# A decoder block on one core: the order of calls of all engines made anew, late inputs queued into later steps, two banks for the first maxima pass, result rows laid out for 2 KB reads

## The chip, the core and the metric

The kernel runs on one core of a Trainium2 chip. The core has five engines, each with its own instruction stream: TensorE (PE, with its weight loads shown apart as PEld), VectorE (DVE), ScalarE (ACT), GpSimd (POOL) and SyncE (SP, which issues most of the DMA transfers). They meet only at semaphores. The metric is the device time of one execution in microseconds, as a median over runs.

## The reference

A pre-norm decoder block on 16 batches of 256 tokens of width 128 (float32), with a context of 1601 rows for each batch:

```python
x = x + attn(layernorm(x))            # 16 heads of 8; scores masked by multiplication, softmax over all 256 keys
x = x + xattn(layernorm(x), ctx)      # one head of 128; q = x W^T + b, keys = values = ctx rows
x = x + ffn(layernorm(x))             # 8 experts (128 -> 256 -> 128), top 2 of softmax + bias, and one shared expert

att = softmax((q @ k.T / sqrt(8)) * tril(ones, -1))
scores = softmax(q @ ctx.T);  out = scores @ ctx
h = silu(x @ w1.T) * (x @ w3.T);  y_e = h @ w2.T          # y = sum over the two chosen e, times softmax weight
```

## The kernel before

A batch b is the unit of the first part. Batches run through a pipeline of five stages, and every engine has a function `step(i)`, called for i from -3 to 21, in which the calls of the stages are written out in the order in which the engine is to run them. Inside, f, g, j, k, l are i + 1, i - 1, i - 2, i - 3, i - 4: one step works on up to five batches. There is no scheduler; what stands in `step` is the order of the engine's queue.

Self-attention. `query_key` projects a batch; ACT and POOL split the result into three bfloat16 parts (`split_cast`, `split_rest`); SP writes the parts to memory (`write_parts`) and reads them back stacked (`load_stack`, halves 0 and 1), so that a contraction over 48 rows gives float32 accuracy. PE then runs twelve `scores(i, u)` (L674 to L706). Each does two things at once: the scores of batch i, queries down the partitions (L696, with the mask added by L704 or L706), whose maxima DVE takes (`alpha_max`, L1273 and L1277), and the scores of batch i - 1, keys down the partitions (L699), which ACT exponentiates (`p_exp`, L1172) and POOL masks (`masked`, L1585). There is one PSUM bank for each of the two:

```python
alpha_bank, gamma_bank = ps[:, A_BANK, :], ps[:, G_BANK, :]
after(pe, "alpha_max", 12 * b + u)      # DVE has read unit u - 1
after(pe, "p_exp", 12 * old + u)        # ACT has read unit u - 1
```

When all maxima of a batch are known, DVE rounds them up (`negative_maxima`), PE transposes them (`maxima_T`, L723), ACT copies them (mT, L1145), and SP sends them (`write_maxima`, L620) to three rows below the stacked queries; the next step's scores 0 wait for that. The values follow as `values` (L736, L739), `out_T`, and the sums of heads on DVE.

Cross attention runs two steps later: SP loads the context transposed (`load_infoT`, 128 x 1601 elements) and as rows (`load_info`, half 0 with 128 x 896 elements, half 1 with 128 x 640 and 65 x 128); PE has `cross_scores` (L916), `cross_transposes` (L936) and `cross_values` (L954), four of each.

The router comes last. PE transposes the second and third normalisation (`norms_T`, L802 and L807). The third needs POOL's `deviation3` (L1493 to L1499) and ACT's `xn` (L1022). Then `gate_logits`, ACT's exponential (`gate_exp`), DVE's `choices` and `places`, and POOL's `send_rows` (L1610), four indirect transfers that put the batch's rows, sorted by expert, into memory.

After the last step comes the experts' part. Four groups of 512 tokens of the shared expert (L243, L254) run first, then 18 pairs of sorted blocks (L292 to L314), whose rows POOL sends home by indirect transfers (`sorted_home`, L507), then the other four groups, then DVE adds the routed rows to each group (`add_back`, L451, two for each of eight groups), and SP writes the output (L662). A shared group needs its tokens split into a high part on ACT (`shared_hi`, L357) and a low part on POOL (`shared_lo`, L515). POOL's order is:

```python
for g in range(2, EARLY): shared_lo(g)       # EARLY = 4
for j in range(SLOTS): sorted_home(j)        # 36
for g in range(EARLY, NGR): shared_lo(g)     # 4 to 7
```

At the start POOL fills `vaug` and `kst` with ones (L1476, L1477), and DVE waits for that before its first instruction; SP queues all inputs before the first step, the whole of x, the weights w2 and a fill of spare rows among them (L549 to L554).

## Time and profile before

| | us |
|---|---|
| runs | 811.91, 814.8, 814.91 |
| median | 814.8 |
| profiled execution, own time | 816.25 |
| its span, first to last instruction | 814.3 |
| start, to the first scores | 0 to 26.95 |
| steps with all stages full | about 108 to 526 |
| drain of the pipeline | 526 to 600 |
| last batch's routing | 600 to 620 |
| shared groups 0 to 3 | 620 to 641 |
| sorted pairs | 642 to 771 |
| shared groups 4 to 7 | 778 to 800 |
| additions and output | 800 to 814 |

The span is what the trace covers; the profiled execution's own time, 816.25, is the number to hold against other runs. In a timeline row the first number is the start, the second the length, and the bracket at the end says how long the engine had been idle before it and which instruction released it.

### The profile page before, as it was taken

Reading aid. Unit: us, or ns where it says so; the run is one execution under the profiler, and the core shown is the slowest. Engines: PE = TensorE matmul, PEld = TensorE weight load, DVE = VectorE, ACT = ScalarE, POOL = GpSimd, SP = SyncE. Lnnn points to the kernel's source line nnn. Section 1 sums busy time; section 2 is a strip of 40 time slices with the busy share of each in tenths; the row PEclk is TensorE's granted clock in tenths of the full one; section 3 lists DMA queues with packets and bytes.
Section 4 is the critical chain, followed back from the end, with each engine's and each line's share of the span. In section 5 each row is a group of like instructions: output and inputs, shape, how many; then the busy total and the mean of one; then the engine's idle time right before and its main releaser. Section 6 shows DMA issues by size and latency. Waiting matters only on the chain.

```text
span 814.3 us, 17234 instructions
## 1 busy us (share of the span) xinstructions
PE 667.7 (82%) x5504; PEld 499.4 (61%) x5504; DVE 445.6 (55%) x1166; ACT 465.2 (57%) x1102; POOL 463.7 (57%) x780
## 2 busy tenths in 40 slices
PE   1557799998989889899899899988845898988772
PEld 0223466776666667666677666667734786877662
DVE  1234556776768576676777767745534422232126
ACT  3124657866867768576686685675532355455520
POOL 5114735777767667676686767666434055545530
PEclk9857789999999999999999999999886999989977
DMA  7333243353343442524434335122131222222183
GB/s 236 69 77 84 71 122 91 99 141 73 112 134 70 129 123 72 149 48 125 134 79 132 73 111 140 29 90 94 55 92 40 54 66 70 76 63 59 37 205 106
DMA packets 70854, 77.94 MB, mean 96 GB/s; under 512 B 9298, under 2 KB 58343, under 8 KB 70640
## 3 DMA queue, kind: packets, MB, share of 16 engines
q1 hardware_dynamic: 66416, 68.39, 32.6%
q0 software_dynamic: 4352, 8.47, 3.0%
q8 instruction: 47, 0.77, 0.4%
q14 instruction: 39, 0.32, 0.1%
HBM read 54.30 MB, written 22.64 MB: 94 GB/s over the span
## 4 chain that ended last, share of the span: by engine, by line
PE 53%; DVE 14%; issue 11%; ACT 10%; POOL 7%; another core or an unknown queue 2%; DMA 1%; SPq 0%; POOLq 0%; ACTq 0%; DVEq 0%
PE banks L292 6%; PE banks L954 6%; PE banks L696 6%; PE banks L916 4%; PE banks L243 3%; PE banks L314 3%; DVE mx L1277 3%; PE banks L936 3%; PE banks L706 3%; POOL sorted_rows L1610 2%; PE banks L736 2%; POOL qk_r L1523 2%; ACT prob L1172 2%; ACT xn L1022 2%
## 5 line engine op out<-in xcount | busy, mean ns | idle before, releaser
L1172 ACT ACTIVATE prob<-banks 128x512 f32<-128x512 f32 x192 | 115.7, 603 | 75.4 <-PE banks L699 53.4
L696 PE MATMUL banks<-kst,qst 48*128 48x128 bf16 (+1 forms) x512 | 79.7, 259 | 54.5 <-DVE mx L1277 13.9
L1277 DVE TENSOR_REDUCE mx<-banks 128x2 f32<-128x512 f32 x128 | 88.0, 688 | 46.1 <-PE banks L706 43.8
L954 PE MATMUL banks<-info,xprobT 128*128 128x128 f32 (+1 forms) x832 | 105.9, 279 | 0.0
L1585 POOL TENSOR_SCALAR_AFFINE_SELECT prob<-prob 128x256 f32<-128x256 f32 (+1 forms) x192 | 93.3, 495 | 19.7 <-ACT prob L1172 19.5
L954 PEld LDWEIGHTS banks<-info,xprobT 128*128 128x128 f32 (+1 forms) x832 | 99.3, 194 | 3.3 <-ACT xprobT L1060 2.8
L696 PEld LDWEIGHTS banks<-kst,qst 48*128 48x128 bf16 x512 | 30.0, 96 | 99.3 <-issue 33.8
L1273 DVE TENSOR_REDUCE mx<-banks 128x4 f32<-128x512 f32 x64 | 44.1, 690 | 83.6 <-PE banks L704 71.3
L1610 POOL DMA_INDIRECT sorted_rows<-row,place x64 | 64.9, 1014 | 43.7 <-DVE place L1428 29.1
L699 PE MATMUL banks<-qst,kst 51*128 51x128 bf16 (+1 forms) x512 | 78.1, 254 | 1.5 <-ACT prob L1172 1.1
L1060 ACT COPY xprobT<-banks 128x512 f32<-128x512 f32 (+2 forms) x128 | 64.9, 507 | 24.4 <-PE banks L936 18.1
L1306 DVE TENSOR_REDUCE xmax<-banks 128x1 f32<-128x896 f32 x64 | 62.6, 978 | 28.1 <-PE banks L916 18.3
L936 PE MATMUL banks<-cst,xprob 128*128 128x128 f32 (+1 forms) x416 | 69.3, 281 | 5.4 <-ACT xprobT L1060 3.0
L487 DVE TENSOR_TENSOR xprobT<-banks,xprob 128x512 f32<-128x512 f32 x36 | 24.9, 692 | 87.7 <-ACT xprob L385 56.7
L1048 ACT ACTIVATE xprob<-banks,xmax 128x896 f32<-128x896 f32 x64 | 60.0, 937 | 10.4 <-DVE xmax L1306 9.6
L507 POOL DMA_INDIRECT routed_out<-vaug,infoT x36 | 35.0, 973 | 44.8 <-ACT vaug L399 36.6
L936 PEld LDWEIGHTS banks<-cst,xprob 128*128 128x128 f32 (+1 forms) x416 | 52.5, 146 | 12.2 <-ACT xprobT L1060 4.2
L1574 POOL TENSOR_TENSOR info_lo<-infoT,info_hi 128x896 fp32r<-128x896 f32 (+1 forms) x32 | 54.2, 1693 | 0.0
L507 POOL DMA_INDIRECT routed_out<-vaug,info x36 | 35.0, 973 | 31.7 <-ACT vaug L399 24.6
L1022 ACT ACTIVATE xn<-xall,rstd 128x128 f32<-128x128 f32 x96 | 42.2, 489 | 16.3 <-POOL rstd L1499 16.2
L916 PE MATMUL banks<-info_hi,q_hi 128*128 128x512 f32 (+1 forms) x96 | 43.0, 448 | 0.0
L385 ACT ACTIVATE xprob<-banks 128x512 f32<-128x512 f32 x36 | 21.7, 604 | 36.3 <-PE banks L292 28.0
(185 smaller groups left out, 1656.7 us busy)
## 6 DMA issues: line engine op xcount, KB each, us to landing
infoT<-in_ctxT SPq DMA_DIRECT2D x16, 800.5 KB
info<-in_ctx SPq DMA_DIRECT2D x16, 448.0 KB
kst<-k_stack SPq DMA_DIRECT2D x32, 192.0 KB
info<-in_ctx SPq DMA_DIRECT2D x16, 320.0 KB
q_parts<-parts SPq DMA_DIRECT2D x32, 96.0 KB, 2.7
k_stack<-parts SPq DMA_DIRECT2D x32, 96.0 KB, 2.7
qst<-q_parts SPq DMA_DIRECT2D x32, 96.0 KB
infoT<-sorted_rows SPq DMA_DIRECT2D x36, 65.0 KB
```

The lines of the kernel that those rows point to most:

```text
L507: pool.indirect_dma_start(dy, bass.IndirectOffsetOnAxis(ap=sorted_in[g % SB][:, j % GT, D + 1:D + 2].bitcast(I32), axis=0), routed[j % 8], ...
L696: pe.matmul(alpha_bank[:, c * w:(c + 1) * w], lhsT=q[:, h, qs], rhs=k[:, h, keys], start=(c == 0), stop=False, skip_group_check=True)
L699: mm = pe.matmul(gamma_bank[:, c * w:(c + 1) * w], lhsT=ko[:, h, olds], rhs=qo[:, h, olds if kind == 0 else slice(0, S)], start=True, stop ...
L916: mm = pe.matmul(ps[:, c, 0:m1 - m0], lhsT=a[:, q], rhs=b[:, m0:m1], start=(n == 0), stop=(n == 2))
L936: mm = pe.transpose(ps[0:w, XT_BANK, (m - parts_of[z][0]) * P:(m - parts_of[z][0] + 1) * P], xprob[UNITS[u][1]][:, o:o + w], ident)
L954: mm = pe.matmul(ps[:, V_BANK, u * P:(u + 1) * P], lhsT=xprobT[hf][0:w, m - blocks[0], :], rhs=info[0:w, m, :], start=(m == blocks[0]), st ...
L1060: act.copy(xprobT[hf][:, m0:m1, :], ps[:, XT_BANK, 0:(m1 - m0) * P].rearrange("p (m n) -> p m n", n=P)).then_inc(s["xt_sb"], 1)
L1172: act.activation(prob[n % 2][:, kind * 512:(kind + 1) * 512], ps[:, G_BANK, :], ACT.Exp, scale=SCALE).then_inc(s["p_exp"], 1)
L1277: dve.tensor_reduce(mx[:, 1, h:h + 2, 0], bank.rearrange("p (c n) -> p c n", c=2), AX.X, ALU.max).then_inc(s["alpha_max"], 1)
L1306: dve.tensor_reduce(xmax[:, u:u + 1], flat(0, HW[UNITS[u][1]]), AX.X, ALU.max, negate=True).then_inc(s["xmax_done"], 1)
L1585: pool.affine_select(out=w, in_=w, compare_op=ALU.is_gt, fill=0.0, base=0, pattern=[[0, 4 if kind == 2 else 2], [1, P]], channel_multiplie ...
L1610: pool.indirect_dma_start(dsort, bass.IndirectOffsetOnAxis(ap=place[:, t, c:c + 1], axis=0), row[:, c, t, :], None, bounds_check=SORTED - ...
```

## The change

It has four parts.

1. Start. POOL's fills of `vaug` and `kst` move into an early step, and DVE no longer waits for them at the start (`value_heads` of batches 0 and 1 does). SP's later inputs are queued at the ends of steps -1, 0, 2 and 3.
2. The first batch's maxima pass uses the two banks in turn, since no second batch needs the other one yet.
3. `step` is written in another order on all five engines.
4. The experts' part: the two halves of shared groups 4 and 5 are made ahead of the sorted pairs, the additions of the sorted experts' rows stand between the last shared groups, addresses are read four at a time, and the rows at home are laid out so that a partition's rows follow each other in memory, 2 KB for a group instead of four pieces of 512 bytes.

The core of the diff (ACT's and DVE's steps cut to the places spoken of):

```diff
-                    if g + 2 < NGR and g + 2 != EARLY and g + 2 != EARLY + 1:
+                    if g + 2 < NGR:
                         shared_hi(g + 2)
...
-                shared_hi(EARLY)
-                shared_hi(EARLY + 1)
                 shared(EARLY, NGR)
...
+                        hidden(g, z)
+                    if g > EARLY:
+                        add_shared(g - 1)
+                    if g >= EARLY + 2:
+                        add_back(2 * (g - EARLY - 2))
+                        add_back(2 * (g - EARLY - 2) + 1)
+                add_shared(NGR - 1)
+                for g in range(2 * (NGR - EARLY - 2), NGR):
                     add_back(g)
 
             return rest
...
-                for g in range(2, EARLY):
+                for g in range(2, EARLY + 2):
                     shared_lo(g)
                 for j in range(SLOTS):
                     sorted_home(j)
-                for g in range(EARLY, NGR):
+                for g in range(EARLY + 2, NGR):
                     shared_lo(g)
...
+        def bank_of(b, u):
+
+            return G_BANK if b == 0 and u % 2 else A_BANK
...
-            sp.dma_start(xall[:, 2 * T:NT, :], xt[:, 2 * T:NT, :]).then_inc(s["x_in"], 16)
-            sp.dma_start(w2_sb[:], w2).then_inc(s["w2_in"], 16)
-            sp.wait_ge(s["pad_done"], 2)
+            def later_inputs(i):
+
+                if i == -1:
+                    sp.dma_start(xall[:, 2 * T:4 * T, :], xt[:, 2 * T:4 * T, :]).then_inc(s["x_in"], 16)
+                elif i == 0:
+                    sp.dma_start(xall[:, 4 * T:NT, :], xt[:, 4 * T:NT, :]).then_inc(s["x_in"], 16)
+                elif i == 2:
+                    sp.dma_start(w2_sb[:], w2).then_inc(s["w2_in"], 16)
...
                 load_w13(f)
+                write_parts(f, 0)
                 load_stack(f, 0)
                 write_maxima(i)
                 load_info(j, 0)
                 load_infoT(g)
+                load_info(j, 1)
                 write_parts(f, 1)
                 load_stack(f, 1)
-                blank_tails(l)
-                load_info(j, 1)
-                write_parts(f + 1, 0)
+                blank_tails(k)
+                later_inputs(i)
...
-            home_tiles = dy.rearrange("(k t p) d -> p k t d", k=TOPK, p=P)
+            home_tiles = dy.rearrange("(k p t) d -> p k t d", k=TOPK, p=P)
...
+                alpha_bank, gamma_bank = ps[:, bank_of(b, u), :], ps[:, G_BANK, :]
...
-                    after(pe, "alpha_max", 12 * b + u)
+                    after(pe, "alpha_max", 12 * b + u - (b == 0))
                 if live(old):
                     if u % 6 == 0:
                         pe.wait_ge(s[f"mrows{a}_in"], 16 * old + 16)
+                        pe.wait_ge(s["alpha_max"], 12 * old + 12)
...
                 f, g, j, k, l = i + 1, i - 1, i - 2, i - 3, i - 4
-                values(j, 2)
-                ranks(g)
-                cross_scores(k, 0)
-                cross_transposes(l, 3, 1)
-                maxima_T(g)
-                values(j, 3)
                 cross_values(l, 3)
                 out_T(j, 0)
+                cross_transposes(k, 0, 0)
                 scores(i, 0)
-                cross_transposes(k, 0, 0)
+                cross_scores(k, 1)
                 out_T(j, 1)
                 scores(i, 1)
-                cross_scores(k, 1)
                 cross_transposes(k, 0, 1)
                 value_heads(i)
+                cross_values(k, 0)
                 scores(i, 2)
-                cross_values(k, 0)
                 value_sums(i)
+                cross_transposes(k, 1, 0)
                 scores(i, 3)
-                cross_transposes(k, 1, 0)
                 norms_T(i)
-                scores(i, 4)
                 cross_scores(k, 2)
                 on_T(i)
+                scores(i, 4)
                 cross_transposes(k, 1, 1)
+                out_proj(j)
                 scores(i, 5)
-                out_proj(j)
+                query_key(i)
                 values(g, 0)
-                query_key(i)
                 scores(i, 6)
-                values(g, 1)
-                scores(i, 7)
                 gate_logits(i)
                 cross_transposes(k, 2, 0)
+                scores(i, 7)
+                values(g, 1)
                 scores(i, 8)
                 cross_scores(k, 3)
                 scores(i, 9)
+                cross_values(k, 1)
+                xn2_T(i)
+                scores(i, 10)
                 cross_transposes(k, 2, 1)
-                xn2_T(i)
-                cross_values(k, 1)
                 cross_query(j)
-                scores(i, 10)
                 cross_values(k, 2)
                 cross_transposes(k, 3, 0)
                 scores(i, 11)
+                ranks(i)
+                cross_scores(j, 0)
+                values(g, 2)
+                values(g, 3)
+                maxima_T(i)
+                cross_transposes(k, 3, 1)
...
+                cross_copy(k, 2, 0)
                 split_cast(f, 1)
                 p_exp(g, 8)
-                cross_copy(k, 2, 0)
+                gate_exp(l)
                 normalised2(j)
                 p_exp(g, 9)
-                gate_exp(l)
...
                 heads_out(g, 1)
+                cross_add(k)
                 head_sums(g, 0)
                 alpha_max(f, 0)
-                cross_add(k)
+                statistics3(k)
                 head_sums(g, 1)
+                cross_max(j, 1)
...
-            for n in range(2):
-                pool.memset(vaug[n][:], 1.0).then_inc(s["pads_done"], 1)
-                pool.memset(kst[n][:], 1.0).then_inc(s["pads_done"], 1)
...
-            pool.iota(home[:].rearrange("p k t -> p (k t)"), pattern=[[P, TOPK * NT]], base=0, channel_multiplier=1
+            pool.iota(home[:].rearrange("p k t -> p (k t)"), pattern=[[B * S, TOPK], [1, NT]], base=0, channel_multiplier=NT
...
                 f, g, j, k, l = i + 1, i - 1, i - 2, i - 3, i - 4
-                row_inputs(l - 1)
-                masked(j, 10)
-                cross_weight(l)
-                info_low(k, 1)
-                masked(j, 11)
-                residual(j)
-                send_rows(l - 1)
-                masked_sums(g)
-                deviation3(l)
-                masked(g, 0)
-                masked(g, 1)
-                normal_heads(j)
-                masked(g, 2)
-                weights_lo(i)
-                masked(g, 3)
-                masked(g, 4)
-                deviation1(f + 1)
-                masked(g, 5)
-                deviation2(j)
-                split_rest(f, 0)
-                masked(g, 6)
-                split_rest(f, 1)
-                masked(g, 7)
                 masked(g, 8)
-                info_low(j, 0)
-                cross_diff(k)
-                cross_den(k)
                 masked(g, 9)
+                masked(g, 10)
+                masked(g, 11)
+                cross_weight(k)
+                row_inputs(l)
+                info_low(j, 1)
+                masked(i, 0)
+                masked_sums(i)
+                deviation3(k)
+                normal_heads(g)
+                masked(i, 1)
+                residual(g)
+                weights_lo(f)
+                blank_stacks(f + 1)
+                masked(i, 2)
+                send_rows(l)
+                masked(i, 3)
+                masked(i, 4)
+                masked(i, 5)
+                deviation2(g)
+                split_rest(f + 1, 0)
+                info_low(g, 0)
+                split_rest(f + 1, 1)
+                deviation1(f + 2)
+                masked(i, 6)
+                masked(i, 7)
+                cross_diff(j)
+                cross_den(j)
```

Three places show how the instructions now stand. The first is SP in a full step, from one block of maxima (`qst<-mT`) to the stack's second half; `q_parts` and `k_stack` are the parts written to memory, `kst` and `qst` the stacked operands read back, `infoT` and `info` the context. Before:

```order
L620 DMA qst<-mT 3x8x256 x2
L573 DMA info<-in_ctx 128x896
L557 DMA infoT<-in_ctxT 128x1601
L592 DMA q_parts<-parts 64x3x256
L594 DMA k_stack<-parts 64x3x256
L594 DMA k_stack<-parts 64x2x256
L594 DMA k_stack<-parts 64x256
L607 DMA kst<-k_stack 48x2048
L610 DMA qst<-q_parts 24x2048
L610 DMA qst<-q_parts 16x2048
L610 DMA qst<-q_parts 8x2048
L575 DMA info<-in_ctx 128x640
```

Now:

```order
L638 DMA qst<-mT 3x8x256 x2
L591 DMA info<-in_ctx 128x896
L575 DMA infoT<-in_ctxT 128x1601
L593 DMA info<-in_ctx 128x640
L594 DMA info<-in_ctx 65x128
L610 DMA q_parts<-parts 64x3x256
L612 DMA k_stack<-parts 64x3x256
L612 DMA k_stack<-parts 64x2x256
L612 DMA k_stack<-parts 64x256
L625 DMA kst<-k_stack 48x2048
L628 DMA qst<-q_parts 24x2048
```

The second half of the context's rows moved from behind the stack's loads to ahead of the parts' writes.

The second place is POOL in the drain, at batch 14's sends (`sorted_rows<-row,place`) and the four instructions of batch 15's third inverse deviation (`rstd`). Before:

```order
L1574 TENSOR_TENSOR info_lo<-infoT,info_hi 128x512
L1610 DMA sorted_rows<-row,place 36864x130 x4
L1493 TENSOR_SCALAR rstd<-mv 128x2
L1494 TENSOR_SCALAR rstd<-mv 128x2
L1496 TENSOR_TENSOR rstd<-rstd,minus_half 128x2
L1499 TENSOR_TENSOR rstd<-rstd 128x2
```

Now:

```order
L1603 TENSOR_TENSOR info_lo<-infoT,info_hi 128x512
L1522 TENSOR_SCALAR rstd<-mv 128x2
L1523 TENSOR_SCALAR rstd<-mv 128x2
L1525 TENSOR_TENSOR rstd<-rstd,minus_half 128x2
L1528 TENSOR_TENSOR rstd<-rstd 128x2
L1639 DMA sorted_rows<-row,place 36864x130 x4
```

The deviation moved ahead of the sends.

The third place is DVE at the end: `prob` is the shared expert's hidden layer, `xall<-banks` its result added, `xall<-w_hi` and `xall<-w_lo` the two routed rows added. Before:

```order
L429 TENSOR_TENSOR prob<-banks,prob 128x512 x4
L434 TENSOR_TENSOR xall<-banks,xall 128x512
L429 TENSOR_TENSOR prob<-banks,prob 128x512 x2
L434 TENSOR_TENSOR xall<-banks,xall 128x512
L429 TENSOR_TENSOR prob<-banks,prob 128x512 x2
L434 TENSOR_TENSOR xall<-banks,xall 128x512 x2
L451 TENSOR_TENSOR xall<-w_hi,xall 128x512
L451 TENSOR_TENSOR xall<-w_lo,xall 128x512
```

Now:

```order
L432 TENSOR_TENSOR xall<-banks,xall 128x512
L449 TENSOR_TENSOR xall<-w_hi,xall 128x512
L449 TENSOR_TENSOR xall<-w_lo,xall 128x512
L449 TENSOR_TENSOR xall<-w_hi,xall 128x512
L449 TENSOR_TENSOR xall<-w_lo,xall 128x512
L427 TENSOR_TENSOR prob<-banks,prob 128x512 x2
L432 TENSOR_TENSOR xall<-banks,xall 128x512
```

Four additions of routed rows moved into each of two gaps between shared groups; eight of the sixteen remain behind the last group.

## Rows read from the trace of the kernel before

**Rows 1.** The page: busy us of each engine, share of the span, instructions.
```profile
PE 667.7 (82%) x5504; PEld 499.4 (61%) x5504; DVE 445.6 (55%) x1166; ACT 465.2 (57%) x1102; POOL 463.7 (57%) x780
```
**Rows 2.** Windows: stretch, length, busy PE, PEld, DVE, ACT, POOL; clock, DMA share, GB/s.
```profile
778.50:799.70 21.20, 21.20 (x112) 18.01 (x112) 7.61 (x11) 5.81 (x10) 3.68 (x3) 0.87 0.78 199
198.24:526.32 328.08, 299.69 (x2852) 219.17 (x2848) 233.29 (x653) 231.63 (x564) 230.71 (x420) 0.99 0.40 104
```
**Rows 3.** Timeline of SP: start, length, the sends of the maxima (mT).
```profile
136.59 0.79 SPq L620 DMA_DIRECT2D qst<-mT  x1
...
198.24 1.59 SPq L620 DMA_DIRECT2D qst<-mT  x2
...
526.32 0.79 SPq L620 DMA_DIRECT2D qst<-mT  x1
```
**Rows 4.** Timeline of PE, 192 to 205: start, length, instruction, idle before and releaser.
```profile
194.03 0.28 PE L696 MATMUL banks<-kst,qst 48*128 48x256 bf16 x1 [0.46 <-DVE mx L1277]
...
197.54 0.27 PE L723 MATMUL banks<-ident_bf,mq 128*48 128x128 bf16 x2 [0.41 <-DVE ohr L1424]
...
204.23 0.28 PE L696 MATMUL banks<-kst,qst 48*128 48x256 bf16 x1 [1.90 <-issue]
```
**Rows 5.** Timelines of POOL and ACT beside it, and of ACT in the sorted pairs.
```profile
202.70 0.98 POOL L1610 DMA_INDIRECT sorted_rows<-row,place  x1 [0.30 <-issue]
...
203.45 0.60 ACT L1172 ACTIVATE prob<-banks 128x512 f32<-128x512 f32 x1 [3.40 <-remote]
...
745.40 0.60 ACT L385 ACTIVATE xprob<-banks 128x512 f32<-128x512 f32 x1 [1.55 <-remote]
```
**Rows 6.** Timeline of all engines, start to the first scores of batch 1.
```profile
5.50 0.30 ACT L1014 CAST ident_bf<-cst 128x128 bf16<-128x128 f32 x1 [3.42 <-DMA cst<-in_consts]
...
6.25 0.29 DVE L1231 TENSOR_TENSOR tri_bf<-cst 128x128 bf16<-128x128 f32 x1 [6.25 <-POOL kst L1477]
...
36.25 0.79 PE L843 MATMUL banks<-xn1T,wq_sb 128*128 128x256 f32 x2
...
45.12 0.60 PE L696 MATMUL banks<-kst,qst 48*128 48x256 bf16 x2 [0.79 <-DVE mx L1273]
...
46.84 0.60 PE L696 MATMUL banks<-kst,qst 48*128 48x256 bf16 x2 [0.79 <-DVE mx L1277]
...
46.87 1.14 SPq L610 DMA_DIRECT2D qst<-q_parts  x3
...
53.03 0.26 PE L696 MATMUL banks<-kst,qst 48*128 48x128 bf16 x1 [2.92 <-DMA qst<-mT]
```
**Rows 7.** Chain of waits that ended last: start, length, what (the first mT).
```profile
50.54 2.35 DMA qst<-mT
```
**Rows 8.** Timeline of PE in the drain: the first and last of three third normalisations.
```profile
537.17 0.41 PE L807 MATMUL banks<-cst,xn 128*128 128x128 f32 x2 [0.72 <-ACT xn L1022]
...
585.79 0.41 PE L807 MATMUL banks<-cst,xn 128*128 128x128 f32 x2 [2.06 <-ACT xn L1022]
```
**Rows 9.** Timelines of DVE and POOL, the last batch's statistics and their taker.
```profile
600.49 0.25 DVE L1247 BATCH_NORM_AGGREGATE mv<-st 128x2 f32<-128x6 f32 x2
...
603.28 0.24 POOL L1493 TENSOR_SCALAR rstd<-mv 128x2 f32<-128x2 f32 x1
```
**Rows 10.** Timelines of PE and DVE from the last sorted pair to the last addition.
```profile
769.83 1.15 PE L314 MATMUL banks<-w_sb,oT 128*128 x8 [0.47 <-ACT oT L391]
...
778.45 0.80 PE L243 MATMUL banks<-qst,w_hi 128*128 128x512 f32 x1 [7.46 <-POOL qst L515]
...
799.74 0.69 DVE L434 TENSOR_TENSOR xall<-banks,xall 128x512 f32<-128x512 f32 x1 [1.09 <-PE banks L254]
...
810.37 0.69 DVE L451 TENSOR_TENSOR xall<-w_lo,xall 128x512 f32<-128x512 f32 x1
```
**Rows 11.** Timeline of SP in a full step: parts written, then the stack read.
```profile
367.09 3.04 SPq L594 DMA_DIRECT2D k_stack<-parts  x3
...
374.12 0.34 SPq L607 DMA_DIRECT2D kst<-k_stack  x1
```

More of the change, by code:

```diff
@@ L496, in rest @@
                         sorted_lo(q // 2 + 1)
-                shared(EARLY, NGR)
-                for g in range(NGR):
+                for g in range(EARLY, NGR):
+                    for z in range(2):
+                        hidden(g, z)
[6 more added lines that the diff above has]
+                for g in range(2 * (NGR - EARLY - 2), NGR):
                     add_back(g)
@@ L628, in step, with rows_at @@
                 load_infoT(g)
+                load_info(j, 1)
                 write_parts(f, 1)
                 load_stack(f, 1)
-                blank_tails(l)
-                load_info(j, 1)
-                write_parts(f + 1, 0)
+                blank_tails(k)
+                later_inputs(i)
             for i in STEPS:
                 step(i)
+            def rows_at(g):
+                return [sp.value_load(from_i[0:1, n:n + 1], min_val=0, max_val=SORTED - P) for n in range(GT * g, GT * g + GT)]
             sp.wait_ge(s["slots_done"], 2)
+            first = rows_at(0)
             sp.wait_ge(s["spare_out"], 16)
@@ L645, in _ @@
             for g in range(SLOTS // GT):
+                at = rows_at(g) if g else first
                 if g >= SB:
@@ L1175, in step @@
                 f, g, j, k, l = i + 1, i - 1, i - 2, i - 3, i - 4
[L1176 to L1192 removed]
+                on_T(j)
+                p_exp(g, 4)
+                cross_exp(k, 2)
+                p_exp(g, 5)
+                cross_copy(k, 1, 1)
+                query_key(f)
+                split_cast(f, 0)
+                p_exp(g, 6)
+                info_high(j, 0)
                 p_exp(g, 7)
                 gate_logits(l)
+                cross_copy(k, 2, 0)
                 split_cast(f, 1)
                 p_exp(g, 8)
[L1197 removed]
+                gate_exp(l)
                 normalised2(j)
                 p_exp(g, 9)
[L1200 removed]
                 xn2_T(j)
[L1202 removed]
+                cross_exp(k, 3)
                 cross_copy(k, 2, 1)
[L1204 removed]
+                p_exp(g, 10)
                 scales(k)
                 cross_query(j)
[L1207 removed]
                 p_exp(g, 11)
+                info_high(j, 1)
                 cross_copy(k, 3, 0)
+                weights_hi(f)
+                normalised1(f + 1)
                 maxima_T(i)
                 cross_copy(k, 3, 1)
+                maxima_exp(i)
                 cross_exp(j, 0)
                 p_exp(i, 0)
[L1214 removed]
                 cross_copy(j, 0, 0)
                 p_exp(i, 1)
[L1217 removed]
                 cross_copy(j, 0, 1)
+                cross_exp(j, 1)
+                normalised3(k)
+                p_exp(i, 2)
+                value_sums(f)
+                cross_copy(j, 1, 0)
+                p_exp(i, 3)
+                norms_T(f)
             for i in STEPS:
@@ L1270, in alpha_max @@
                 dve.wait_ge(s["alpha_ps"], 12 * b + u + 1)
-                bank = ps[:, A_BANK, :]
+                bank = ps[:, bank_of(b, u), :]
                 if kind == 0:
@@ L1298, in value_heads @@
                     dve.wait_ge(s["v_ps"], b + 1)
+                    if b < 2:
+                        dve.wait_ge(s["pads_done"], 4)
                     dve.tensor_tensor(vaug[b % 2][:, :, :, 0:HE], ps[:, MISC, 0:S].rearrange("p (t h e) -> p t h e", t=T, e=HE),
@@ L1483, in _, with blank_stacks @@
             pool.iota(pad[:, D + 1:D + 2].bitcast(I32), pattern=[[0, 1]], base=NOWHERE, channel_multiplier=0).then_inc(s["pad_done"], 1)
-            pool.iota(home[:].rearrange("p k t -> p (k t)"), pattern=[[P, TOPK * NT]], base=0, channel_multiplier=1
+            pool.iota(home[:].rearrange("p k t -> p (k t)"), pattern=[[B * S, TOPK], [1, NT]], base=0, channel_multiplier=NT
                       ).then_inc(s["home_done"], 1)
             shared_lo, moe_rest = moe_pool(pool)
+            def blank_stacks(i):
+                if i == 0:
+                    for n in range(2):
+                        pool.memset(vaug[n][:], 1.0).then_inc(s["pads_done"], 1)
+                        pool.memset(kst[n][:], 1.0).then_inc(s["pads_done"], 1)
             def inverse_deviation(b, mvt, r, aggr, eps, rs, used):
```

58 lines of the change are left out of this document (17 added, 41 removed).

## Prediction

> **What bounds the kernel now.** I read the page's busy shares first: TensorE (PE) is busy 82% of the span, no other engine more than 61%, and that one is PE's own weight load [rows 1]. Only PE can be the bound over most of the time, and what the change can win lies in stretches where PE waits. The windows by stretch show the loop's share: between 198.24 and 526.32 us PE is busy 299.7 of 328.1 us, so idle 28.4 [rows 2]. The timeline of SyncE (SP) gives the beat of the loop, since each step sends one transposed block of maxima (mT): 136.59, 198.24 and 526.32 [rows 3]. The two steps up to 198.24 take 30.8 us each, the ten after it 328.08 / 10 = 32.8.
>
> In PE's own timeline of the step that ends at 198 the reader should look only at the brackets: 0.46 us before scores 10 (a maximum that DVE takes late, behind the router's choices) and 0.41 before the transposition of the maxima. Then 1.90 us stand before scores 1, put down to "issue", so to nothing that the profile knows [rows 4]. At that moment ACT has waited 3.40 us for a releaser called remote, while POOL issues its four indirect sends of routed rows, the last from 202.70 to 203.68 [rows 5]. I call this the hole. It appears in the steps after 198 and not in the two before: it is the 2.0 us by which they differ.
>
> **The start.** DVE's first instruction starts at 6.25, waiting for POOL's fill of kst, although ACT had the constants at 5.50 [rows 6]: that fill goes to a later step, -0.75. In step 0 the maxima pass is a ping-pong on one bank: scores 10 starts at 45.12, scores 11 at 46.84, so 1.72 us a unit, of which PE waits 0.79 for DVE's reduction [rows 6]. With two banks a unit costs PE's own 0.93, say 1.0. Five units stand ahead of query_key(0), but other work fills part of their gaps, so I give them 2.0 of the 5 x 0.7. Query_key(0) moves from 36.25 to 33.5. From there a fixed chain runs to batch 1's stacked operands: the last loads are issued from 46.87 for 1.14 us [rows 6], and another load on that queue took 2.35 to land [rows 7], so 50.4, 14.1 behind query_key. Scores of batch 1 can start at 33.5 + 14.1 = 47.6 instead of 53.03 [rows 6]: **-5.4**. The wait for mT, which ended last before, comes 6 x 0.7 earlier still and is covered. Ends: -2 (only the fill and the first units count) and -9 (the late inputs, now queued behind the first stacks, also shorten the loads).
>
> **The loop's own order.** The new order touches each of the small idles. The transposition now stands behind the ranks, the cross scores and both remaining value blocks, so its 0.41 goes; the exponentials for the router are issued earlier on ACT, so part of 0.46 goes [rows 4]; in exchange less PE work stands between the transposition and scores 0, which need mT copied, sent and landed (2.35 us for the last part alone, [rows 7]), and I expect some 0.3 more there. Net I take -0.4 a step; the ends are 0 and -1.0 (both idles and something of the third). Over the 13 steps from 105 to 526: **-5.2** (0 to -13). The moves of DVE's sums and statistics I cost at nothing: they stand beside PE work, and DVE is idle 45% [rows 1]; without that cover another wait like the 0.46 before scores 10 would stand in each step [rows 4].
>
> **The hole.** The four sends move from behind the last masked unit to behind the third masked unit of the next batch: a few microseconds later, and still four in a row. The same late release appears elsewhere: in the sorted phase ACT waits 1.55 us on remote at 745.40 [rows 5], where POOL again issues indirect sends one behind the other and no load of context runs. So the sends themselves seem to make it, and it should move with them, at the same price: **0** (ends: -20, if it goes whole, 10 x 2.0; +5, if it lands where all engines are fuller).
>
> **The drain.** PE waits three times for the third normalisation, 0.72 us the first time and 2.06 the last, some 4 together [rows 8]. The releaser is ACT, which itself waits for POOL's inverse deviation, and that stands behind four sends. In the new order it stands ahead of them. What is late next is the router's choice; I take three quarters, **-3.0** (0 to -4).
>
> **The last batch.** DVE has the statistics at 600.49 + 0.25, POOL takes them up at 603.28, behind batch 14's sends [rows 9]. With the deviation ahead of the sends the chain of the last batch (normalise, gate, choose, place, send, split for the shared expert) starts 2.5 us earlier, and PE stands nearly still until it is over: **-2.5** (-1 to -4).
>
> **The end.** PE stands still 7.46 us, waiting for POOL's low half of shared group 4, which is queued behind the last six sends home [rows 10]. Now both halves of groups 4 and 5 are made long before, and PE goes on at 771.0 (769.83 + 1.15, [rows 10]). Four shared groups took 21.2 us at a mean granted clock of 0.87 [rows 2]; at full clock that is 21.2 x 0.87 = 18.4, so with no pause ahead the last addition of the shared expert ends near 790.1 instead of 800.4. Behind it stood sixteen additions of the sorted experts, until 811.06, 0.66 each [rows 10]. Eight of them now stand between the groups, eight remain, 5.3: 795.4. The reads back (4.2 MB, at the 199 GB/s of that stretch, [rows 2]) start as before, when the last send home is done, and the last cannot land much before 795 if they keep their speed. So DVE ends between 795.4 and 797, and if the groups pay the low clock once more, at 798.2; behind it come the same 3.2 us to the end of the span. I take 797: **-14** (-8, if the additions wait for the reads, to -16).
>
> **The loads on SP.** Here the change adds a wait. The second part of the context (info1: 128 x 640 and 65 x 128 elements of 4 bytes, 353 KB) was issued behind the loads of the second stack, and now goes ahead of its parts. In the step at 367 the stack's load is issued 374.12 - 370.13 = 4.0 us after the parts' last issue [rows 11], with info0 and infoT ahead, 128 x 896 and 128 x 1601 elements, 1,249 KB. If all of the 4.0 were these bytes, 353 KB more would cost 1.1 us; if none, nothing. Scores 6 need this stack roughly 13 us after scores 0, and by my count of the new order they have 0 to 1 us to spare. I take 0; ends 0 and +1.1 a step. The Trainium skill ("DMA: Bandwidth & Descriptors", section "Queues, rings and completion order") says that each DMA engine takes the descriptors of one queue in the order of its ring, and SP has one such queue. By that rule the stack pays for the bytes put ahead of it, so the upper end would hold; no run so far shows the new place.
>
> **The sum.** -5.4 - 5.2 + 0 - 3.0 - 2.5 - 14 = -30.1. The profiled execution took 816.25 us (span 814.3); it gives 786.1. It stands 1.45 above the median of the three runs, 814.8, so against the median 784.7: I say **785**. A measurement of this kernel can tell about 0.5%, 4.1 us, from no change.
>
> **The rivals.**
> *The hole shrinks or goes.* The context's loads are now issued some microseconds before the sends, not in the same stretch, and the step that ends at 198 had sends and no hole of its own [rows 3]. If the collision of both is what delays the semaphores, 1 to 2 us a step come back: 785 - 10 to 785 - 20, about 770. Against it: the remote wait at 745.40 without any such load. Chance 0.28.
> *New waits in the loop.* The stack behind info1, and mT with less work to cover it, cost about +1 us a step: 785 + 13 = 798 (795 to 804). For it: rows 11; against it: the spare microsecond. Chance 0.15.
> *Slower than before.* The same place, stronger: if the second stack comes more than 30.1 / 13 = 2.3 us late in every step, the gains at start and end are eaten. At 3 us late it would be 785 + 39 = 824. It needs 353 KB to cost 3 us, where 1,249 KB cost at most 4.0. Chance 0.04.
> *The change does little of what it says.* The ends are bound by the reads and by the chains of stacks, the loop gives nothing: -2 - 1 - 8 = -11, 804. Chance 0.03.
> *The forecast*, 774 to 796: 0.50.
>
> **How the numbers follow.** The likeliest case gives 785. The range takes in all of it, most of the case without the hole and of the case of new waits: 762 to 804; about 0.15 is left outside. Faster by more than 0.5%: the forecast, the hole's case, nearly all of the new waits and of the little-done case, 0.91; within 0.5%: 0.05, between the new waits and the slower case; slower: 0.04. Most of the chance has one sign, so no second range is needed.
>
> **What would show it.** Right, step by step: scores of batch 1 near 47.6 us; SP's mT beats 32.4 apart in the steps with sends, and one wait of about 2 us in PE's timeline while POOL sends, now near scores 2 to 4; no wait on ACT's third normalisation in the drain; no pause of PE before the shared expert's fifth group, and DVE's last addition some 26 us after the last product of the sorted experts (771.0 to 797), not 40. Wrong: beats of 30.5 (the hole is a collision), beats of 33 or more with a wait of scores 6 on the stacks' DMA (the loads), or the last additions waiting on DMA (the reads bind the end).

## The result, and the profile after

The changed kernel takes **763.28 us** (median of 10 runs, 755.05 to 768.27) against 814.75 for the kernel before (10 runs): a ratio of 0.9352, 95% interval 0.9316 to 0.9387. Some runs of each kernel fall into a slower state, and every ratio here is that of the means of the others alone, so it is not the quotient of the medians beside it. I had said 785, from 762 to 804. The sign was right; the gain, 51.5 us, is 1.7 times the 29.8 I forecast, and the median lies at the very edge of my range. The profiled execution took 764.86 us, its span is 762.8.

By stretches of the two spans (814.3 and 762.8), cut at the same events:

| stretch | before | after | change | forecast |
|---|---|---|---|---|
| start to the mT of the third step | 105.34 | 99.57 | -5.8 | -5.4 |
| 13 steps, mT to mT | 420.98 | 394.44 | **-26.5** | **-5.2** |
| drain and last batch, to the shared expert's first product | 94.07 | 91.17 | -2.9 | -5.5 |
| shared groups 0 to 3 and sorted pairs | 150.59 | 147.39 | -3.2 | 0 |
| last product of the pairs to the end | 43.32 | 30.23 | -13.1 | -14 |
| sum | 814.3 | 762.8 | -51.5 | -30.1 |

The two spans are one trace each; two later traces of the changed kernel give the second row 398.4 and 397.4. So one row carries most of the error. The window of the changed kernel shows the same ten steps as [rows 2] did, now 304.0 us long and not 328.1. PE is idle 12.7 us in them (304.03 - 291.33), before 28.4:

```profile
189.98:494.01 304.03, 291.33 (x2847) 219.60 (x2845) 222.69 (x653) 232.70 (x561) 229.83 (x420) 0.99 0.41 113
```

SP's timeline gives the beat that stood in [rows 3]. Here are two beats in the middle, 30.1 us apart:

```profile
280.39 1.59 SPq L638 DMA_DIRECT2D qst<-mT  x2
310.49 1.59 SPq L638 DMA_DIRECT2D qst<-mT  x2
```

All the brackets of PE's timeline between these two beats follow (compare [rows 4]): three small ones, and no 1.90 before scores 1.

```profile
282.88 0.21 PE L720 MATMUL banks<-kst,qst 48*128 48x128 bf16 x1 [0.30 <-issue]
293.69 0.28 PE L720 MATMUL banks<-kst,qst 48*128 48x256 bf16 x1 [0.36 <-DVE mx L1300]
296.25 0.23 PE L720 MATMUL banks<-kst,qst 48*128 48x128 bf16 x1 [0.29 <-DMA qst<-q_parts]
```

The four sends are still four in a row, now from 320.08 to 325.02 in the next step. This is the timeline of POOL, PE and ACT beside them (compare [rows 5]):

```profile
320.08 1.11 POOL L1639 DMA_INDIRECT sorted_rows<-row,place  x1 [0.17 <-issue]
...
323.89 0.27 PE L723 MATMUL banks<-qst,kst 51*128 51x256 bf16 x1
...
324.05 0.97 POOL L1639 DMA_INDIRECT sorted_rows<-row,place  x1 [0.30 <-issue]
...
324.21 0.60 PE L867 MATMUL banks<-xn1T,wq_sb 128*128 128x256 f32 x2
...
324.99 0.60 ACT L1196 ACTIVATE prob<-banks 128x512 f32<-128x512 f32 x1 [0.74 <-PE banks L723]
```

The reader is to see that ACT still starts 0.83 us after the end of the product it waits for (324.99 - 324.16), but PE does not notice: it has the next query and key projection to do. In [rows 5] ACT had waited 3.40 us. Its product was this row of PE's timeline of the kernel before, so 2.32 us of that were a late signal (203.45 - 201.13), and PE stood still behind it:

```profile
200.91 0.22 PE L699 MATMUL banks<-qst,kst 51*128 51x128 bf16 x1
```

At the start, the timeline of PE, ACT and SP shows query_key at 33.90 (I had said 33.5), the last of the twelve units at 40.88 instead of 46.84, and batch 1's first scores at 49.03 instead of 53.03 (compare [rows 6]; I had said 47.6):

```profile
33.90 0.64 PE L867 MATMUL banks<-xn1T,wq_sb 128*128 128x256 f32 x1
...
40.88 0.61 PE L720 MATMUL banks<-kst,qst 48*128 48x256 bf16 x2
...
44.18 0.37 ACT L1169 CAST mT<-banks 48x256 bf16<-48x256 f32 x1 [1.05 <-PE banks L747]
...
44.83 1.14 SPq L628 DMA_DIRECT2D qst<-q_parts  x3
46.01 1.67 SPq L638 DMA_DIRECT2D qst<-mT  x2
...
49.03 0.26 PE L720 MATMUL banks<-kst,qst 48*128 48x128 bf16 x1 [4.88 <-DMA qst<-mT]
```

In the drain, PE's timeline shows what became of the waits of [rows 8] and [rows 9]:

```profile
550.93 0.41 PE L831 MATMUL banks<-cst,xn 128*128 128x128 f32 x2 [0.20 <-ACT xn L1046]
555.25 1.09 PE L960 MATMUL banks<-cst,xprob 128*128 128x128 f32 x4 [2.11 <-ACT xprobT L1084]
...
569.58 0.66 PE L831 MATMUL banks<-cst,xn 128*128 128x128 f32 x2 [4.98 <-ACT xn L1046]
...
585.18 0.77 PE L243 MATMUL banks<-qst,w_hi 128*128 128x512 f32 x1 [10.18 <-POOL qst L521]
```

And at the end, PE's and DVE's timelines answer to [rows 10]: the first product of shared group 4 starts at 732.33 beside the last products of the pairs, and the last addition stands 27.5 us behind them (760.09 - 732.57), where it was 40.1.

```profile
730.49 2.08 PE L314 MATMUL banks<-w_sb,oT 128*128 x16
732.33 0.48 PE L243 MATMUL banks<-qst,w_hi 128*128 128x512 f32 x1
...
759.40 0.69 DVE L449 TENSOR_TENSOR xall<-w_lo,xall 128x512 f32<-128x512 f32 x1
```

### The profile page after: what moved, and what is told of

Its sections match the earlier page's. It is cut to its first block, busy times and chain, and to the rows that moved or that the text cites. A ratio compares the mean times of both kernels' runs of the same rounds, so it can differ in the third digit from the quotient of the medians.

```text
span 762.8 us, 17238 instructions
## 1 busy us (share of the span) xinstructions
PE 651.5 (85%) x5504; PEld 497.6 (65%) x5504; DVE 430.7 (56%) x1166; ACT 467.7 (61%) x1102; POOL 463.1 (61%) x780
## 3 DMA queue, kind: packets, MB, share of 16 engines
q1 hardware_dynamic: 60672, 68.39, 32.8%
## 4 chain that ended last, share of the span: by engine, by line
PE 63%; issue 10%; POOL 6%; DMA 6%; DVE 5%; ACT 5%; SPq 4%; another core or an unknown queue 0%; POOLq 0%; ACTq 0%; DVEq 0%
PE banks L978 10%; PE banks L292 7%; PE banks L940 6%; PE banks L720 6%; PE banks L314 4%; PE banks L960 4%; PE banks L760 3%; PE banks L730 2%; DMA qst<-q_parts 2%; DMA k_stack<-parts 2%; PE banks L243 2%; PE banks L303 2%; PE banks L728 2%; POOL sorted_rows L1639 2%; PE banks L723 1%
## 5 line engine op out<-in xcount | busy, mean ns | idle before, releaser
L978 PEld LDWEIGHTS banks<-info,xprobT 128*128 128x128 f32 (+1 forms) x832 | 102.0, 194 | 2.5 <-issue 1.0
L720 PEld LDWEIGHTS banks<-kst,qst 48*128 48x128 bf16 x512 | 29.9, 97 | 83.9 <-issue 28.0
L960 PEld LDWEIGHTS banks<-cst,xprob 128*128 128x128 f32 (+1 forms) x416 | 48.5, 146 | 8.3 <-ACT xprob L1072 4.5
L513 POOL DMA_INDIRECT routed_out<-vaug,info x36 | 35.0, 974 | 26.5 <-ACT vaug L399 18.1
L1046 ACT ACTIVATE xn<-xall,rstd 128x128 f32<-128x128 f32 x96 | 42.3, 492 | 13.1 <-POOL rstd L1528 13.1
L760 PE MATMUL banks<-prob,vaug 128*32 128x256 f32 x512 | 42.2, 402 | 0.0
```

What stands on the lines that cost most here:

```text
L513: pool.indirect_dma_start(dy, bass.IndirectOffsetOnAxis(ap=sorted_in[g % SB][:, j % GT, D + 1:D + 2].bitcast(I32), axis=0), routed[j % 8], ...
L720: pe.matmul(alpha_bank[:, c * w:(c + 1) * w], lhsT=q[:, h, qs], rhs=k[:, h, keys], start=(c == 0), stop=False, skip_group_check=True)
L760: pe.matmul(o[32 * c:32 * c + 32, :], lhsT=vaug[b % 2][:, 0, 4 * n + c, :], rhs=prob[n % 2][:, c * S:(c + 1) * S], start=True, stop=False, ...
L960: mm = pe.transpose(ps[0:w, XT_BANK, (m - parts_of[z][0]) * P:(m - parts_of[z][0] + 1) * P], xprob[UNITS[u][1]][:, o:o + w], ident)
L978: mm = pe.matmul(ps[:, V_BANK, u * P:(u + 1) * P], lhsT=xprobT[hf][0:w, m - blocks[0], :], rhs=info[0:w, m, :], start=(m == blocks[0]), st ...
```

## The experiments

The level of the kernel before differed from one group of runs to the next (medians 827.11, 821.67, 814.21 and 818.46; the groups are runs 1 to 4, then 5, 6 and the context of 8, then 7 and the rest of 8, then 9 and 10), so each kernel is given as a ratio to the kernel before in its own group. Every kernel computes the whole block. A beat, below, is the mean of the ten steps of [rows 2], and a sum of waits goes over 190 to 490 us.

My first theory after the result was the rival's: the late signals come when the sends and the loads of the context collide, and the new order has parted them. The other theory was that the sends alone make them.

**1. The old order with the sends moved.** POOL's step:

```diff
-                send_rows(l - 1)
                 masked_sums(g)
...
                 masked(g, 2)
+                send_rows(l - 1)
```

> The kernel before, with one call moved: POOL's four sends of a batch stand behind the third masked unit of the next batch, not ahead of its first. The loads of the context stay. Collision theory (signals come some 2 us late only while the sends and the loads of the context run at once): the pause of about 2 us before scores 1 goes in all ten steps, -20 us, and the third normalisation no longer waits in the drain, -5: about 790. Theory of the sends alone (four sends in a row delay signals wherever they stand): the pause moves by 3 to 5 us and stays, -5 in all: about 810.

Measured: 835.36, ratio 1.0071 (1.0032 to 1.011). Slower by 0.7%; neither theory had that. DVE and PE show why, in their timelines at the new place, where the last send ends at 284.85:

```profile
285.66 0.42 DVE L1357 TENSOR_TENSOR xall<-banks,xb 128x256 f32<-128x256 f32 x1 [2.48 <-remote]
...
286.19 0.67 PE L843 MATMUL banks<-xn1T,wq_sb 128*128 128x256 f32 x2 [1.94 <-issue]
...
288.67 1.08 PE L736 MATMUL banks<-prob,vaug 128*32 128x256 f32 x8 [0.59 <-POOL prob L1585]
```

The pause has moved with the sends, to query_key: it isn't bound to scores 1. And a new wait has come: PE's values wait for POOL's masks. In the old order POOL waits at the head of its step for ACT's exponential of the maxima anyway (`masked_sums`), and the sends had stood in that wait for nothing.

**2. The changed order with the sends ahead of masked unit 0.**

```diff
                 info_low(j, 1)
+                send_rows(l)
                 masked(i, 0)
...
-                send_rows(l)
```

> The changed kernel, with the four sends moved ahead of the first masked unit, so that they run while the context is loaded. Collision theory: a pause of about 2 us comes back in most of the 13 steps with sends, +20 to +26, and the deviation stands behind the sends again, +5: 785 to 792. If the gain came from the rest of the new order and not from the place of the sends: +5 at most, 763 to 768.

Measured: 789.77, ratio 0.9528 (0.9473 to 0.9583). The pause is back, at some 14 us (0.9528 less 0.9352), and the waits on remote sum to 57.2 us, where the three traces of the changed kernel have 0, 4.4 and 0. Timelines of PE, ACT and POOL:

```profile
326.88 0.97 POOL L1639 DMA_INDIRECT sorted_rows<-row,place  x1 [0.30 <-issue]
...
328.82 0.60 ACT L1196 ACTIVATE prob<-banks 128x512 f32<-128x512 f32 x1 [3.54 <-remote]
...
329.84 0.94 PE L978 MATMUL banks<-info,xprobT 128*128 128x128 f32 x6 [1.24 <-ACT xprobT L1084]
```

So the place decides what the sends cost. Both theories allow that, since the context is being loaded there.

**3. The old order with the 800 KB load off the sends.**

```diff
-                load_infoT(g)
...
                 load_stack(f, 1)
+                load_infoT(g)
```

> The kernel before, with one load moved: the transposed context (800 KB) is queued behind the loads of the second stack, some 6 to 10 us later, so behind the sends. The sends stay. Collision theory: the pause before scores 1 shrinks or goes, -10 to -20: 795 to 805, unless the later context makes its own waits in the cross scores. Sends alone: the pause stays, 812 to 818.

Measured: 843.39, ratio 1.0168 (1.0105 to 1.0231). The pause stayed: the waits on remote sum to 75.0 us, and to 75.7 in the trace of run 4, which has the old loop in the same group. Steps of 34 to 37 us appeared. This speaks against the collision, but not cleanly, because the stacks' loads run beside the sends as before.

**4. The old order with the new experts' part alone** (part 4 of the change; the other three are left as before).

> The kernel before, with the changes to the experts' part alone (shared groups 4 and 5 split early, additions between the last groups, addresses four at a time, rows at home laid out for 2 KB). By the prediction -14: 801. If the reads bind the end: -8, 807.

Measured: 813.97, ratio 0.9799 (0.9725 to 0.9874), which on 814.75 us is -16, from -10 to -22, with the -14 inside. The trace is sharper: from the last product of the pairs to the end of the span it takes 30.2 us, the kernel before 43.3. The term of the end stands.

**5. The changed kernel, unaltered, and with its sends parted.**

```diff
                 masked(i, 2)
-                send_rows(l)
+                send_rows(l, 0)
                 masked(i, 3)
+                send_rows(l, 1)
...
```

> The changed kernel once more, unaltered, as the measure for the three beside it on one chip: 0.935 of the kernel before, whatever the chip's own level.

> The changed kernel, with one of the four sends behind each of the masked units 2 to 5, where the four stood behind unit 2. If late signals come with four sends in a row and the new place only hides them, spreading gives nothing here: 0 to -3 us against the changed kernel. If POOL's masked units behind the sends hold up PE, -3 to -8.

Measured: 767.68, ratio 0.9377 (0.9263 to 0.9491), and 764.33, 0.9366 (0.9275 to 0.9458). The beats are 30.7 and 30.4. In their new place the four in a row cost nothing that these runs can tell, which is some 9 us. The signals are also less late there: beside the sends ACT's exponentials and DVE's maxima start at most 1.6 us behind the product they wait for in three traces, most of the late ones 0.6 to 0.9. In the kernel before it was up to 2.7 (269.67 - 266.99):

```profile
266.60 0.39 PE L704 MATMUL banks<-mask_bf,ident_bf 128*128 128x512 bf16 x1
...
269.67 0.69 DVE L1273 TENSOR_REDUCE mx<-banks 128x4 f32<-128x512 f32 x1 [2.83 <-remote]
```

**6. The old order with the sends parted and moved.**

```diff
+                send_rows(l - 1, 0)
                 weights_lo(i)
                 masked(g, 3)
+                send_rows(l - 1, 1)
...
```

> The kernel before, with the sends moved as in the run with later sends, but one behind each of the masked units 2 to 5. If four sends in a row make the late signals, the pause of about 2 us goes and the drain's wait too: 20 to 25 us less than the kernel before. If each send makes its own delay wherever it stands: no gain, as with the four moved together (-5 to +6).

Measured: 822.39, ratio 1.0051 (1.0008 to 1.0093). No gain, but no single wait on remote is left either between 190 and 490 us. What took its place are POOL's masks: PE's values wait 2.00 us for them in one step, and POOL waits 114.6 us in the whole execution for ACT's exponential of the maxima, where it had waited 64.5.

```profile
255.48 0.64 PE L736 MATMUL banks<-prob,vaug 128*32 128x256 f32 x8 [2.00 <-POOL prob L1585]
```

So the old order can't take the sends later, parted or not. That left the price of the pause there unmeasured; run 9 measures it.

**7. The changed kernel with the sends early, but parted; and with the 800 KB load brought onto the sends.** The first has the sends ahead of masked unit 0 and behind units 0, 1 and 2; the second has the SP edit of run 3.

> The changed kernel, with the sends in the early place that cost 14 us when the four stood there in a row, but one by one: ahead of masked unit 0 and behind units 0, 1 and 2. If it is four sends in a row that make signals late, the waits on remote go and the time is that of the changed kernel, 0.935 to 0.94 of the kernel before. If it is the early place (where PE, ACT and DVE wait for one another, and the context is being loaded), the loss stays, 0.95 to 0.955.

> The changed kernel, with its sends where they are, four in a row, and the load of the transposed context (800 KB) queued behind the second stack's loads, so that it runs together with the sends. Collision theory: late signals return, 1 to 2 us a step, 0.95 to 0.96 of the kernel before. If the loads have no part in it: 0.935 to 0.94, and waits on remote stay as few as in the changed kernel; up to 0.945 if the later context is waited for itself.

Measured: 760.31, ratio 0.9323 (0.9263 to 0.9383), and 757.97, ratio 0.9277 (0.9211 to 0.9343). The waits on remote and the loss are gone in the first, at the place where four in a row had given 0.9528; the second has no loss, and its signals are no later (at most 1.4 us), though the biggest load now lies on the sends. The collision with that load falls: it takes sends in a row.

They are not the whole condition. In the trace of the kernel before the first row of sends, 168.00 to 173.07, stands in the same place, as close, with infoT's load issued at 169.51 as in every step, and its signals are on time: PE's product ends at 170.23, and ACT starts 0.03 us later.

```profile
170.01 0.22 PE L699 MATMUL banks<-qst,kst 51*128 51x128 bf16 x1
...
170.26 0.60 ACT L1172 ACTIVATE prob<-banks 128x512 f32<-128x512 f32 x1 [1.11 <-PE banks L699]
```

In run 4's trace ACT does wait on remote, 1.71 us, at the first row. What tells one row from another is not shown.

**8. Smaller parts: the second bank, the layout, and the context's second half back behind the stack.**

```diff
-            return G_BANK if b == 0 and u % 2 else A_BANK
+            return A_BANK
...
-            home_tiles = dy.rearrange("(k p t) d -> p k t d", k=TOPK, p=P)
+            home_tiles = dy.rearrange("(k t p) d -> p k t d", k=TOPK, p=P)
...
                 load_stack(f, 1)
+                load_info(j, 1)
```

> The changed kernel with one bank for the first batch's maxima, as before the change. By the prediction's term the twelve units take 1.7 us each again; the first scores of batch 1 start 2 to 5 us later, and so does the end.

> The changed kernel with the rows at home laid out as before, so that a group is read back in pieces of 512 bytes. The prediction gave the layout nothing by itself but set a bound by the reads' speed: if the reads bind the end, +2 to +5 us behind the last sorted pair; if not, 0.

> The changed kernel, with the second half of the context's rows queued behind the second stack's loads again, as before the change. In the changed kernel PE waits 5.3 us in all for stacked operands in the loop; if the 353 KB ahead of them cause that, -3 to -5 us. If the stack is late for another reason, 0, and a later context may cost up to +5.

One bank: 775.13 (two runs), ratio 0.9505 (0.9393 to 0.9616). In its trace the last unit starts at 47.80 and batch 1's scores at 54.09, 5.1 us later than with two; of the rest of its loss some lies in the end, 37.3 us long at a granted clock of 0.83 (the changed kernel: 30.2 at 0.90), so it isn't the bank's. Layout of 512-byte pieces: 765.43, ratio 0.9392 (0.9314 to 0.947), end 31.6 us against 28.9 to 31.2 in the three runs of the changed kernel: 0 to 3 us, not told from nothing. Context behind the stack: 764.68, ratio 0.9337 (0.9247 to 0.9427): the same time. PE's waits for the stacks' loads between 100 and 494 us fall from 4.1, 2.4 and 4.3 (three runs of the changed kernel) to 0.5. That is what the 353 KB cost there: some 0.3 us a step.

**9. The old order, every call in its old place, the sends parted by fills.** `gap` is an unused tile; the second kernel has the fill behind the second send alone.

```diff
                         pool.indirect_dma_start(dsort, ...).then_inc(s["sent"], 16)
+                        if TOPK * t + c in (0, 1, 2):
+                            pool.memset(gap[:, TOPK * t + c, :], 0.0)
```

> The kernel before, every call in its old place, with a fill of an unused 128 x 512 tile between one send and the next. POOL waits there for ACT anyway. If four sends in a row make the late signals, the pause before scores 1 goes: -12 to -20 us, 0.975 to 0.985 of the kernel before, and no waits on remote. If the early place or the loads make them: 1.00 to 1.01, and the waits on remote stay.

> The same with one fill alone, between the second and the third send. If it takes three or four in a row, as much as with three fills: 0.975 to 0.985. If two in a row are enough, about 1.00. Half the gain would say that each send behind another adds its part.

Measured: 801.24, ratio **0.9794** (0.9738 to 0.9849) with three fills, and 807.87, **0.9878** (0.9827 to 0.9929) with one. The kernel with three fills does more work than the kernel before and is 17 us faster (818.46 - 801.24). POOL's timeline with the fills:

```profile
195.19 1.11 POOL L1611 DMA_INDIRECT sorted_rows<-row,place  x1 [1.67 <-DVE place L1429]
196.31 0.55 POOL L1614 MEMSET gap<- 128x512 f32 x1
197.02 0.97 POOL L1611 DMA_INDIRECT sorted_rows<-row,place  x1 [0.17 <-issue]
```

The view of waits, 190 to 490 us, sums the releases by remote (total, times, longest), first of the kernel before, then with one fill; with three fills it has no such line:

```profile
ACT prob L1172 <- remote: 18.1, 6, 3.4
DVE mx L1273 <- remote: 11.0, 5, 2.8
ACT xprobT L1060 <- remote: 4.0, 4, 1.3
DVE den L1344 <- remote: 3.6, 4, 1.3
```

```profile
ACT prob L1173 <- remote: 6.8, 5, 1.7
DVE den L1345 <- remote: 6.6, 8, 1.6
DVE mx L1278 <- remote: 1.0, 2, 0.6
```

36.7, 14.4 and 0 us; the beats are 32.8, 32.0 and 31.1. The view counts only what it puts down to remote; with one fill other late signals, of 1.0 to 1.5 us, stand in it under PE. A good half of the gain (10.6 of 17.2 us) comes with half the row, as it would if each send close behind another adds its part.

**10. Both of the free edits together, beside the changed kernel.** The sends early and parted, and the transposed context behind the second stack.

> The changed kernel with the sends spread from the early place (ahead of masked unit 0 and behind units 0, 1 and 2) and the transposed context loaded behind the second stack. Neither cost anything alone (0.932 and 0.928 of the kernel before); together 0.925 to 0.935, so 0 to -8 us against the changed kernel beside it.

> The changed kernel, unaltered, on the same chip: 0.935 to 0.938.

Measured: 755.81, ratio 0.9251 (0.9202 to 0.9301), and 767.71, ratio 0.9385 (0.9338 to 0.9433). The two intervals don't touch: it is 11.9 us faster than the changed kernel in the same group, and beats both kernels. Its beat is 29.9, with 28.9 us of PE work in a step (the changed kernel beside it: 30.7 and 29.3), and no wait for the stacks' loads is left. Which of the two edits gives the gain is not separated: alone, in another group, they gave 0.9323 and 0.9277.

## Why the prediction was wrong

**What failed** is the step "The hole": "the sends themselves seem to make it, and it should move with them, at the same price: 0". Its first half is right, but for rows like the first one (run 7): parting the sends removes the waits on remote in both orders, and runs 1 and 2 show the pause following them. Its second half is wrong: the price isn't the sends' but the place's. Between scores 0 and 1 PE, ACT and DVE wait for one another, and there the late signals cost 1.7 us a step (32.8 less the 31.1 of run 9), 17 us in all; over the 13 steps of the table 18.2 (420.98 less 402.75 in the trace of run 9). At the new place they cost nothing that can be told (run 5), and going back to an early place brings some 14 us back (run 2). Two things are different at the new place. PE has cross scores, a projection and values in hand, and in the step shown it goes on while ACT is 0.83 us late. And the signals are late by less, mostly 0.6 to 0.9 us and not up to 2.7. Which of the two saves how much no run separates, and why they are less late is not shown. I had the lateness as a fixed length of time to carry along, and asked neither how late a signal would be where it landed nor what PE would be doing there, though the order of calls told the second.

The rival that came near in time, "the hole shrinks or goes" (about 770), was wrong in its mechanism: runs 3 and 7 speak against a collision with the load of the transposed context, and the step that I held up for it, the one that ends at 198, had both together and its signals on time. I had called beats of 30.5 the sign of a collision, and 30.4 came: that sign could not tell a collision from a cheaper place.

**The loop's own order**, -5.2, measured -8.3: the 13 steps take 402.75 us in the old order without waits on remote (run 9) and 394.44 in the changed one. In the trace of run 10, from the group of run 9, they take 397.40, which makes it -5.4. With the -18.2 of the sends it makes the row of -26.5. The size was near, but by luck: I had counted PE's brackets alone, -0.4 a step. The 0.41 went, as forecast, and 0.30 stands before scores 0, as forecast too; but over the nine steps before the last PE's idle time fell by only 0.2 us a step (12.24 to 10.65 in all), and its busy time by 0.7, from 29.80 us a step (268.22 in run 9) to 29.12 (262.12). Why it fell with nearly the same number of products (2573 and 2567) isn't shown.

**The start**, -5.4, measured -5.8 where the full steps begin, but by another way: batch 1's scores came only 4.0 earlier, because what ended last there is still mT, which I had put out of the way: ready at 44.55, it is issued at 46.01, behind the stack's loads on SP's queue. With one bank they come 5.1 later (run 8).

**The drain and the last batch**, -5.5, measured -2.9. The waits I named went (0.20 where 2.06 had stood, and the last batch's third normalisation waits 4.98 where it had waited 7.4). Something else was late next: 2.11 us before the cross transposes, and 10.18 us before the shared expert where 8.97 had stood before. My three quarters were too much.

**The end**, -14, measured -13.1, and -13.1 with that part alone (run 4). The reads did not bind it. The -3.2 ahead of it, in the shared groups and the pairs, for which I had no term, is not explained: run 4's trace, with the new experts' part and the old loop, takes 152.6 us there, the kernel before 150.6, the changed one 147.4.

**The new wait on SP**, taken as 0 with an end of +1.1 a step, is about 0.3 a step in the trace, though moving the load back doesn't show in the time (run 8). The rule of the Trainium skill that I weighed there ("DMA: Bandwidth & Descriptors", "Queues, rings and completion order"), that each DMA engine takes a queue's descriptors in ring order, is borne out in its sign: PE's waits for the stacks go from 2.4 to 4.3 us down to 0.5 when the 353 KB go behind them. Its price is below the bytes' share of the 4.0 us, which I had put at 1.1. The rival that made the kernel slower by that wait was never near.

## What to carry to other kernels

A long wait that the profile gives to "issue" or "remote" may have a cause all the same: look for what runs beside it on an engine that nobody waits for, and part it or move it in a kernel of its own. A disturbance moved to another place has to be priced anew there, by how long it lasts there and by the work that the waiting engine still has in hand. And before an instruction is moved in a hand-written order, look at whether it stands in a wait that makes it free: the sends of the old order did, and both ways of placing them later were dearer (runs 1 and 6).

## What the runs showed of the hardware

Four indirect DMAs that POOL issues one behind the other, 0.30 us apart, can make signals from PE reach ACT and DVE up to 2.7 us late (269.67 against 266.99 in the kernel before), though not in every row (run 7). With 0.55 us of POOL work between them no wait on remote is left, and with one such gap of three they fall to 14.4 us from 36.7. A useless fill made a kernel 17 us faster. By which path the issue of these DMAs delays the signals of other engines is not shown by any run here and stays open.
